# Third attention's keys and values projected during the first routing, part kept in SBUF, the rest stored and loaded by tile

**Trace summary.** The page is one execution under the profiler, slowest core; times in us unless marked ns, Lnnn a source line. Parts: engine busy times, 40 slices in busy tenths (PEclk is TensorE's granted clock), DMA queues, the critical chain, the costliest instruction groups (busy, mean ns, idle before and its releaser), DMA issues. The chain is left out here.

```text
span 1664.3 us, 43734 instructions
## 1 busy us (share of the span) xinstructions
PE 1335.9 (80%) x15232; PEld 1026.0 (62%) x15232; DVE 1051.4 (63%) x3243; ACT 849.2 (51%) x2251; POOL 536.7 (32%) x974
## 2 busy tenths in 40 slices
PE   6999979998599994139997699888549956778887
PEld 3677755555366664129996477666449944566666
DVE  4888847999699987334444556563622125799665
ACT  2666636787677773222221355444214426677565
POOL 4555411110211105730001744543530038832332
PEclk9999995999799995569999899999769987699698
DMA  4422310000000001127664111110113311101001
GB/s 140 147 105 105 110 60 3 18 16 19 5 2 0 0 2 40 51 81 209 205 205 144 56 37 42 44 39 28 60 56 117 114 51 42 39 23 30 1 14 39
DMA packets 99442, 103.97 MB, mean 62 GB/s; under 512 B 11200, under 2 KB 82880, under 8 KB 99136
## 3 DMA queue, kind: packets, MB, share of 16 engines
q1 hardware_dynamic: 71488, 75.37, 14.4%
q0 software_dynamic: 8192, 16.79, 3.5%
q10 hardware_dynamic: 19584, 9.44, 1.9%
HBM read 64.86 MB, written 36.70 MB: 61 GB/s over the span
## 5 line engine op out<-in xcount | busy, mean ns | idle before, releaser
L2429 ACT ACTIVATE e_silu<-e_H 128x256 f32<-128x256 f32 x120 | 42.6, 382 | 143.7 <-DVE e_y L2384 89.6
L2518 PE MATMUL e_H<-e_xT,e_w_up 128*128 128x256 f32 x480 | 112.1, 384 | 0.0
L479 ACT ACTIVATE a_PT<-a_ST 128x1024 f32<-128x1024 f32 x64 | 65.6, 1025 | 76.8 <-PE a_ST L546 76.8
L434 DVE TENSOR_REDUCE a_mx<-a_S 128x8 f32<-128x1024 f32 x64 | 78.1, 1221 | 31.9 <-PE a_S L519 31.7
L2518 PEld LDWEIGHTS e_H<-e_xT,e_w_up 128*128 128x128 f32 x480 | 89.5, 193 | 10.9
L1353 ACT ACTIVATE a_xT<-a_pQ 128x128 f32<-128x128 f32 (+1 forms) x44 | 14.3, 326 | 152.2 <-PE a_pQ L1442 74.3
L2371 DVE TENSOR_TENSOR e_h<-e_silu,e_H 128x256 f32<-128x256 f32 x120 | 47.7, 420 | 58.2 <-ACT e_silu L2429 58.1
L519 PE MATMUL a_S<-a_qkM,a_qk 32*128 32x512 f32 x256 | 78.8, 693 | 5.9 <-DVE a_mx L434 5.9
L1412 ACT ACTIVATE a_h<-a_SO,a_w_down 128x256 f32<-128x256 f32 x128 | 50.3, 475 | 64.8 <-PE a_SO L1580 62.5
L1328 DVE COPY a_rowsT<-a_pK 128x256 f32<-128x256 f32 x32 | 13.6, 425 | 106.6 <-PE a_pK L1569 106.6
L1181 POOL DMA_INDIRECT slots_in<-R,r_put x64 | 63.2, 987 | 38.8 <-DVE r_put L1298 21.6
(11 more groups left out here) (426 smaller groups left out, 4137.8 us busy)
## 6 DMA issues: line engine op xcount, KB each, us to landing
slots_in<-Y SPq DMA_DIRECT2D x32, 512.0 KB, 3.2
e_w_up<-in_f_dram SPq DMA_DIRECT2D x40, 384.0 KB, 3.0
e_w_down<-in_f_dram SPq DMA_DIRECT2D x40, 192.0 KB, 2.7
e_rows<-slots_in SPq DMA_DIRECT2D x40, 128.0 KB, 2.7
slots_out<-e_y ACTq DMA_DIRECT2D x40, 128.0 KB, 2.7
a_rows<-slots_in SPq DMA_DIRECT2D x32, 128.0 KB, 2.1
slots_out<-a_y ACTq DMA_DIRECT2D x32, 128.0 KB, 1.9
W<-in_wpack_dram SPq DMA_DIRECT2D x1, 3276.5 KB, 12.2
```

The lines of the kernel that those rows point to most:

```text
L434: nc.vector.tensor_reduce(mx[:, p % 2, 2 * half:2 * half + 2], S[:, :, :].rearrange("p g (h k) -> p g h k", k=D), AX, ALU.max).then_inc(s_ ...
L479: nc.scalar.activation(PT[:, p % 2, 2 * half:2 * half + 2].rearrange("p g h k -> p g (h k)"), ST[:, :, :], ACT.Exp, scale=SCALE).then_inc( ...
L2518: i = nc.tensor.matmul(H[:, banks * p + b, CHUNK * c:CHUNK * (c + 1)], up[:, p, at:at + P], xT[:, p, :], start=True, stop=True)
```

**Starting point.**

| | before |
|---|---|
| time, median of 3 runs | 1675.51 us |
| the profiled execution's own time | 1666.14 us |
| its span | 1664.3 us |
| TensorE busy (PE) | 1335.9 us, 80% |
| VectorE busy (DVE) | 1051.4 us, 63% |
| ScalarE busy (ACT) | 849.2 us, 51% |
| GpSimd busy (POOL) | 536.7 us, 32% |
| mean granted clock of TensorE | 0.882 |
| read from HBM, written to it | 64.86 MB, 36.70 MB |

**Task.**

```python
x = x + _L1_ffn_ref(_layernorm(x), gate_w, w1, w2, w3)      # top 2 of 8 experts
x = x + _L2_xattn_ref(_layernorm(x), ctx_1024, Wq, Wk, Wv, Wo, bo)
x = x + _L2_ffn_ref(_layernorm(x), Wr, br, W1, b1, W2, b2)  # top 2 of 8 experts
...
def _L2_xattn_ref(x, context, Wq, Wk, Wv, Wo, bo):
    q = heads(x @ Wq)           # 128 -> 8 heads of 64
    k = heads(context @ Wk)
    v = heads(context @ Wv)
    attn = softmax(q k^T / 8)
    return (attn v) @ Wo + bo
```

**Modification.** The projections of keys and values leave the loop of the third attention. `mixture_stage` makes them between its routing groups: 64 fills of one PSUM bank (16 pairs of tiles, each two halves of the keys and the values of two tiles), 12 of them ahead of the counts of each of the last three groups and 28 after the last. ScalarE copies each to SBUF. The keys of the first 8 pairs stay in net.KV; those of the other 8, and all values with their column of ones, are stored to memory, and the third attention loads them straight into k and V.

```diff
+AHEAD = NT // 2
+KEPT = AHEAD // 2
+FILLS = 4 * AHEAD
+FILLED = (0, 0, 0, 12, 24, 36)
...
 # attention2_mixture_stage
-        cK = sb("cK", [P, 2, 2, P])
-        cV = sb("cV", [P, 2, P])
+        kept = net.KV[:, :, :].rearrange("p (i a) n -> p i (a n)", a=NT // KEPT).rearrange("p i (j t) -> p i j t", j=4)
...
             def load_keys(i, p):
-                free(sp, s_k, i, per=2)
-                sp.dma_start(cK[:, p], pairs[i]).then_inc(s_cK[p], 16)
+                if i >= KEPT:
+                    if i >= KEPT + 2:
+                        sp.wait_ge(s_S, 2 * i - 2)
+                    sp.dma_start(k[:, p].rearrange("p j t -> p (j t)"), net.dram["keys_ahead"][i - KEPT]
+                                 ).then_inc(s_k[p], 16)
 
             def load_values(u, p):
-                free(sp, s_v, u)
-                sp.dma_start(cV[:, p, :], net.dram["ctxT"][u]).then_inc(s_cV[p], 16)
+                free(sp, s_o, u)
+                sp.dma_start(V[:, p].rearrange("p n c -> p (n c)"), net.dram["values_ahead"][u]).then_inc(s_V[p], 16)
...
             def project(i, a):
                 pair = i // 2
-                landed(pe, s_cK, pair, pair % 2)
-                free(pe, s_ks, i, bufs=1)
-                for j in range(2):
-                    at = P * (2 * a + j)
-                    m = nc.tensor.matmul(pK[:, 2 * P * j:2 * P * j + 2 * P], w("a2_wk", at, at + P),
-                                         cK[:, pair % 2].rearrange("p a t -> p (a t)"), start=True, stop=True)
-                m.then_inc(s_k, 1)
                 pe.wait_ge(s_xts, i + 3)
...
-            def values(u, p):
-                landed(pe, s_cV, u, p)
-                pv_read(u + 9)
...
             def scores(u, p):
                 done(pe, s_qs, u // 2 * 2 + 1)
-                done(pe, s_ks, u // 2 * 2 + 1)
+                i = u // 2
+                if i >= KEPT:
+                    landed(pe, s_k, i - KEPT, (i - KEPT) % 2)
+                keys = k[:, i % 2] if i >= KEPT else kept[:, i]
...
             def product_v(u, p):
                 done(pe, s_pts, u)
-                done(pe, s_vs, u)
+                landed(pe, s_V, u, p)
...
 # mixture_stage
+        pA = [pX, H[:, 4], H[:, 5]]
...
         def _(sp):
+            def load_context(i, p):
+                free(sp, s_made, i, per=4)
+                sp.dma_start(cT[:, p], pairs[i]).then_inc(s_cT[p], 16)
+
+            def send(i, p):
+                done(sp, s_taken, i, per=4)
+                if i >= KEPT:
+                    sp.dma_start(net.dram["keys_ahead"][i - KEPT], keys[:, p]).then_inc(net.s_keys[p], 16)
+                for t in range(2):
+                    sp.dma_start(net.dram["values_ahead"][2 * i + t], values[:, p, t].rearrange("p n c -> p (n c)")
+                                 ).then_inc(net.s_values[p], 16)
+
+            pipeline(sp, AHEAD, [(0, load_context), (1, send)], straight=True)
             pipeline(sp, n, [(3, load_down), (0, load_rows), (1, load_up)])
...
         def _(act):
+            def take_ahead(lo, hi):
+                for f in range(lo, hi):
+                    i, half = divmod(f, 4)
+                    done(act, s_made, f)
+                    src = pA[f % 3][:, 0:512]
...
+                    nc.scalar.activation(dst, src, ACT.Copy).then_inc(s_taken, 1)
...
                 if g + 1 < len(GROUPS):
                     take_gt(g + 1)
+                take_ahead(FILLED[g], FILLED[g + 1])
                 act.wait_ge(s_arg, g + 1)
...
+            take_ahead(FILLED[-1], FILLS)
...
         def _(pe):
+            def project_ahead(lo, hi):
+                for f in range(lo, hi):
+                    i, half = divmod(f, 4)
+                    p, out = i % 2, pA[f % 3]
+                    if half == 0:
+                        landed(pe, s_cT, i, p)
+                    free(pe, s_taken, f, bufs=3)
+                    if half < 2:
...
+                    else:
...
+                    k.then_inc(s_made, 1)
...
                 if g + 1 < len(GROUPS):
                     gates(g + 1)
+                project_ahead(FILLED[g], FILLED[g + 1])
                 pe.wait_ge(s_sel, g + 1)
...
+            project_ahead(FILLED[-1], FILLS)
             pe.wait_ge(s_rank, len(GROUPS))
+            pe.wait_ge(s_taken, FILLS)
...
 # kernel
+    dram["keys_ahead"] = nc.dram_tensor("keys_ahead", (AHEAD - KEPT, P, 8 * P), F32).ap()
+    dram["values_ahead"] = nc.dram_tensor("values_ahead", (NT, P, 8 * 65), F32).ap()
```

More of the change, by code:

```diff
@@ L1096, in attention2_mixture_stage @@
         h, y = sb("h", [P, 2, HC, CHUNK]), sb("y", [P, 2, NSL, D])
-        pQ, pK, pV, pT = [ps(n, [P, 512]) for n in ("pQ", "pK", "pV", "pT")]
+        pQ, pX, pV, pT = [ps(n, [P, 512]) for n in ("pQ", "pX", "pV", "pT")]
         SO = ps("SO", [P, 4, 512])
@@ L1101, in attention2_mixture_stage @@
         pZ = pT
[L1102 to L1108, removed]
+        H, pY = SO, pT
+        s_bo = sem("bias_added")
+        s_k = [sem("k_even"), sem("k_odd")]
+        s_V = [sem("V_even"), sem("V_odd")]
+        s_xt, s_xts, s_q, s_qs = [sem(n) for n in ("xt", "xt_out", "q", "q_out")]
+        s_S, s_mx, s_sub, s_exp = [sem(n) for n in ("scores", "max", "sub", "exp")]
         s_pt, s_pts, s_o, s_rd, s_zn = [sem(n) for n in ("pt", "pt_out", "o", "rden", "zn")]
@@ L1138, in _ @@
             clear_stale(net, sp)
-            pairs = net.dram["ctxT"].rearrange("(i a) d t -> i d a t", a=2)
+            for p in range(2):
+                sp.wait_ge(net.s_values[p], 16 * (NT // 2))
+                sp.wait_ge(net.s_keys[p], 16 * ((AHEAD - KEPT) // 2))
             def load_keys(i, p):
-                free(sp, s_k, i, per=2)
-                sp.dma_start(cK[:, p], pairs[i]).then_inc(s_cK[p], 16)
+                if i >= KEPT:
[3 more added lines that the diff above has]
+                                 ).then_inc(s_k[p], 16)
             def load_values(u, p):
-                free(sp, s_v, u)
-                sp.dma_start(cV[:, p, :], net.dram["ctxT"][u]).then_inc(s_cV[p], 16)
+                free(sp, s_o, u)
+                sp.dma_start(V[:, p].rearrange("p n c -> p (n c)"), net.dram["values_ahead"][u]).then_inc(s_V[p], 16)
             pipeline(sp, NT, [(2, when_pair(load_keys)), (7, load_values)], straight=True)
@@ L1176, in _ @@
             rn.setup(pool)
-            nc.gpsimd.memset(V[:, :, :, 64:65], 1.0).then_inc(s_ones, 1)
             def scatter(v):
@@ L1343, in _ @@
         def _(act):
-            act.wait_ge(s_ones, 1)
             def take_xt(i):
@@ L1363, in take_half @@
                 return fn
[L1365 to L1369, removed]
             def exps(u, p):
@@ L1395, in _ @@
                     take_xt(t - 3)
-                for lag, fn in ((11, take_zt), (9, take_v), (5, take_half(q, pQ, s_q, s_qs)),
-                                (5, take_half(k, pK, s_k, s_ks)), (13, when_pair(apply))):
+                for lag, fn in ((11, take_zt), (5, take_half(q, pQ, s_q, s_qs)),
+                                (13, when_pair(apply))):
                     if 0 <= t - lag < NT:
@@ L1472, in pv_turn @@
                 pv_read(t - 1)
-                if t >= 10:
-                    pe.wait_ge(s_vs, min(t - 9, NT))
             def gate(v, p):
@@ L1509, in scores @@
                             i = nc.tensor.matmul(S[t, half, T * j:T * j + T], q[r, u // 2 % 2, j, at],
-                                                 k[r, u // 2 % 2, j, at], start=True, stop=True)
+                                                 keys[r, j, at], start=True, stop=True)
                 i.then_inc(s_S, 1)
@@ L1551, in _ @@
                 for lag, fn in ((17, when_group(counts)), (16, gate), (12, output), (10, product_v),
-                                (11, transpose_z), (9, values), (7, scores)):
+                                (11, transpose_z), (7, scores)):
                     if 0 <= t - lag < NT:
@@ L1561, in _ @@
             pe.wait_ge(s_zn, NT)
-            pe.wait_ge(s_ks, NT)
             pe.wait_ge(s_zts, NT)
@@ L2149, in mixture_stage @@
         pX, pY = ps("pX", [P, 512]), ps("pY", [P, 512])
+        cT = sb("cT", [P, 2, 2, P])
+        keys, values = sb("keys", [P, 2, 8 * P]), sb("values", [P, 2, 2, 8, 65])
+        kept = net.KV[:, :, :].rearrange("p (i a) n -> p i (a n)", a=NT // KEPT)
+        s_cT = [sem("cT_even"), sem("cT_odd")]
+        s_ones, s_made, s_taken = [sem(k) for k in ("ones", "ahead", "ahead_out")]
         s_up, s_down = [sem("up_even"), sem("up_odd")], [sem("down_even"), sem("down_odd")]
@@ L2201, in _ @@
             sp.dma_start(down[:, 0, :], own[:, UP:WB]).then_inc(s_down[0], 16)
+            pairs = net.dram["ctxT"].rearrange("(i a) d t -> i d a t", a=2)
+            def load_context(i, p):
[9 more added lines that the diff above has]
+            pipeline(sp, AHEAD, [(0, load_context), (1, send)], straight=True)
             pipeline(sp, n, [(3, load_down), (0, load_rows), (1, load_up)])
@@ L2403, in take_gt @@
```

(31 more changed lines are left out.)

**Forecast.** It took TensorE to bound much of the third attention and GpSimd's scatters to set the first routing. From 1675 us, minus 30 (attention), plus 40 (routing), less 2 (clock) gave 1683 us, 1652 to 1712 eight times in ten.

**After the run.**

| | before | after |
|---|---|---|
| time, median of 10 runs | 1669.03 us | 1718.38 us |
| lowest, highest | 1664.02, 1677.26 | 1705.74, 1723.55 |
| the profiled execution's own time | 1666.14 us | 1714.6 us |
| its span | 1664.3 us | 1712.8 us |
| TensorE busy | 1335.9 us | 1390.4 us |

The account below looks back on a forecast made before the run.

Parts of the forecast that it names:

- my +40 in the routing: First routing: the moved fills make the first expert start about 40 us late.
- my -30 in the attention: Third attention: 20 tiles gaining 1.5 us each as TensorE loses the key and value products, 30 us in all.
- The last scatters start 32 us later: First routing: late groups take 15 us of fills plus 14 of scaling and ranks, against 20, delaying the last scatters 32 us.
- a lead of 20 us: First routing: routing runs some 20 us ahead of GpSimd's scatters at the end.
- The last 28 fills end 10 us behind the scatters: End of first routing: the 28 fills left after the last group end 10 us behind the last scatters.
- TensorE is nearly idle there: First routing: TensorE busy only 1.1 of 20 us in 680 to 700, though counts wait behind 12 fills.
- 20 tiles of the attention gain 1.5 us each: Third attention: where TensorE is nearly all on the path, 20 tiles save 1.5 us each, 30 us.
- The query projection waits 0.5 us a tile: Third attention: the query projection waits for ScalarE's copy of the transposed tile, no longer covered by key products; 0.5 us a tile.
- DMA has room for the loads: Third attention: DMA, busy 14 to 15%, can take the added key and value loads.
- 2 us back because the clock is up when the experts begin: Experts after the first routing: TensorE's clock is already up at their start, saving 2 us.
- The rival, 1650 us: Fills raise the clock and hide in routing's slack (25 us lost), attention gains 50; faster by over 1% had 0.24.
- the wait of VectorE and GpSimd for each other: Third attention, 1040 to 1080: VectorE and GpSimd, which also scatters, wait for each other once a tile; those tiles gain little.

**Why the prediction failed.**

The main cause of the outcome is the move itself: 64 fills placed in the first routing cost 57 us there, and the third attention gave back only 14 (a fill is the products for one PSUM bank of keys or values and ScalarE's copy of it). With the fills and the attention of before the kernel took 1733.07 us, some 58 more than before; with 8 of the 64 fills and the whole new attention, 1671.83 us, level with before.

**Direction.** I had 1683 us with 0.40 on no change and 0.36 on slower; measured are 1718.38, beyond my range of 1652 to 1712; the kernel before is at 1669 over ten runs, so that I had 8 us of loss and 46 came. Both large terms were off the same way: +57 for my +40 in the routing, -14 for my -30 in the attention.

**The last scatters start 32 us later: right in size, by luck.** Measured 33.4. My 32 does not follow from the terms beside it: three late groups at 29 us against 20 are 27 us, and a lead of 20 us would leave 7 of them. Nor did it come about as I said. I gave a group 15 us of fills and 14 of scaling and ranks; the two full periods were 35.3 and 29.8 us. And routing did not run 20 us ahead of the scatters at its end: before, GpSimd had waited 4.2 us for the last group's rows, which ScalarE began to scale only at 708.5. What made up for some of the longer periods was VectorE. Before, it took 15.6 us from the last counts (691.5) to the last weights (707.1), with dependent steps 1.4 us apart that take 0.25 in other groups; after, 2.8 us, with all its steps 0.25 apart. With 8 fills it took 15.6 us again. These 13 us would fill the gap between the 57 us lost and 64 fills at the 1.1 us that 8 of them cost each (70 us); what makes the steps slow or quick is not shown.

**The last 28 fills end 10 us behind the scatters: the failed step.** They end 22.5 us behind them (789.4 against 766.9), and add 23.6 us between the last group's first scatter and the first expert. I took a fill at 1.05 us, its price in a queue that never runs dry (1.10 with the values' products counted in full). Behind the scaling ScalarE took 38.5 us to copy the 28, 1.37 each. In these 38.5 us TensorE was busy 28.0, at a mean granted clock of 0.87; the other 10.4 are waits. ScalarE stood still for up to 5 us at fixed copies, with TensorE behind it, and TensorE waited 2.4 us for the context's tiles. The lower clock cost more over all 64: TensorE's records of them add to 82.3 us where they had 70.5. Last, SyncE asks for the first expert's rows only 3.4 us after the last copy, behind three stores, and the first transpose comes 5.7 us after that copy; no run moved that load ahead. The stores have a small part at most: with 2.1 MB stored in place of 12.7 the stretch from first scatter to first expert was 147.4 us, where it is 151 to 155 with all of them.

**TensorE is nearly idle there: the reading behind the 40 us.** I said that the counts of a group wait behind its fills, and still priced 67 us of fills at 40, as if the rest had room. The idle time (TensorE busy 1.1 of 20 us from 680 to 700) was real, but it was time in which its queue waited for the next group. A fill ahead of the counts delays them, and a fill behind the last group ends after it; ScalarE's copies stand in its queue behind the scaling in the same way. With all 64 behind the last group the stretch from first scatter to first expert was 164 us, 13 more than with the change, and 8 fills alone cost 9 us.

**20 tiles of the attention gain 1.5 us each: this step failed too.** It forecast 30 us, and 14 came (7 in the trace with 8 fills). The attention's loop, from first residual to last, went from 230.8 to 214.4 us, and ten early tiles, where TensorE had been busy 66.1 of 70 us at full clock, now take 67 us instead of the 55 that my 1.5 us a tile makes of them. So I was right that TensorE set the loop before, and wrong on how far the next limit lies. TensorE is busy 54.6 of the 67 us. Added products of the keys' size, which nothing waits for, brought its clock from 0.92 back to 1.00 and the ten tiles to 63 us, against 66.5 to 70.9 in the five kernels without them: so of the 12 us missing there about 4 go with the clock and the copy's wait that these products fill. What holds the other 8 is not shown, but TensorE's amount of work does not, as more of it made nothing longer. Over the whole loop they changed nothing beyond the spread (216.5 us; 212 to 220 in four kernels without them). "TensorE: Matmul & The Clock Gate" of the Trainium skill says in its section "HAM oscillation — how this bites in real kernels" that a wait between stretches of products, there for DMA, puts TensorE back at half rate, and that the next stretch starts at it. The trace agrees, with waits here for ScalarE's copy: the query products have a mean of 503 ns in this loop after and 399 before, at a mean granted clock of 0.88 and 0.96.

**The query projection waits 0.5 us a tile: about right.** Its wait for the copy of the transposed tile grew from 10.8 us in 8 waits to 27.2 us in 31, which is 0.5 us for each of 32 tiles.

**DMA has room for the loads: right.** With nearly all of them left out the loop took 220 us, not less.

**2 us back because the clock is up when the experts begin: about nothing.** The experts' stretch went from 170.2 to 169.5 us.

**The rival, 1650 us.** It asked for fills that hide and an attention still bound by TensorE; neither happened.

**What stays open.** In every second of ten early tiles of the new loop VectorE and ScalarE wait some 2 us or more on TensorE after its recorded products have ended, also with the loads left out. Before the change VectorE had waits of that kind too (11.5 us in five at the attention's denominators, in the ten tiles), though TensorE's records cover 66.1 of the 70 us. They may be what keeps two tiles at 12.5 to 14 us in all these kernels, as may the wait of VectorE and GpSimd for each other that I had named; no run took either away. "Runtime: NRT & Kernel Launch" of the Trainium skill, section "Instruction fetch mechanics", says that instructions come in blocks of 16 KiB and that this is mostly hidden. The trace agrees on the size (16 packets, 0.26 MB in 1060 to 1240 us), one about every 11 us. Between 1047 and 1108 us they came 4 to 11 us apart and none inside these waits, so the trace does not tie the waits to them. What spaces VectorE's steps 1.4 us apart in the last group, and what stops ScalarE at fixed copies, was not tried either.

**What to carry to other kernels.**

An engine that idles because its queue waits for a chain has no room for work placed in that chain: ask which instruction stands behind the new work, on each engine and each DMA queue it uses, and count it in full unless that instruction has slack. Here the price was 0.9 us for each of 64 fills and 1.1 for each of 8. Price moved work at the clock and waits of the place it goes to, and before counting what leaves a busy loop, look for the next limit: 70.5 us of work left TensorE and 14 came back.

**What the runs showed of the hardware.**

- Work that TensorE does in batches between waits runs slower though it is the same: 388 to 395 ns a record in the attention before, 430 to 487 in the routing, where the granted clock of the stretches lies between 0.67 and 0.84.
- Added products can be free: with two more a tile, ten tiles went from 67 to 63 us as the granted clock went from 0.92 to 1.00 (66.5 to 70.9 us in five kernels without them).
- ScalarE, VectorE and TensorE each stand still at fixed places in the program for 1 to 5 us with no releaser in the records, ScalarE for 5.05 and 5.02 us at the same copy with 2.1 and 12.7 MB stored, TensorE also with the loads left out.
